# Second spline convolution of a graph network: gathered rows handed over by quads instead of halves

**Trace summary.** The page is one execution under the profiler, slowest core; times in us unless marked ns, Lnnn a source line. Parts: engine busy times, 40 slices in busy tenths (PEclk is TensorE's granted clock), DMA queues, the critical chain, the costliest instruction groups (busy, mean ns, idle before and its releaser), DMA issues. The chain is left out here.

```text
span 4832.7 us, 56801 instructions
## 1 busy us (share of the span) xinstructions
PE 2203.9 (46%) x13313; PEld 1650.5 (34%) x13314; DVE 2451.9 (51%) x5691; ACT 508.9 (11%) x1175; POOL 3063.3 (63%) x3124
## 2 busy tenths in 40 slices
PE   0155200450066665444436656745551045555676
PEld 0144100450044444334434323434441034444444
DVE  8876401561177776211117744997772033333587
ACT  2122000000011110000000013002220011111000
POOL 0677777777677776677755677716777767777100
PEclk9999999985588887555558956965555555555798
DMA  1000000000311115222220013000000020001200
GB/s 38 1 2 2 3 3 13 2 2 13 48 52 52 52 49 46 55 52 52 50 35 1 5 41 81 1 0 2 2 2 2 5 38 13 13 13 13 4 0 4
DMA packets 175820, 104.36 MB, mean 22 GB/s; under 512 B 130037, under 2 KB 137973, under 8 KB 175477
## 3 DMA queue, kind: packets, MB, share of 16 engines
q0 software_dynamic: 99584, 42.14, 7.5%
q1 hardware_dynamic: 69589, 60.21, 4.7%
q10 hardware_dynamic: 6592, 1.44, 0.1%
HBM read 79.23 MB, written 24.33 MB: 21 GB/s over the span
## 5 line engine op out<-in xcount | busy, mean ns | idle before, releaser
L184 POOL DMA_INDIRECT rec_c<-recC,row_c x416 | 448.2, 1077 | 285.4 <-DVEq L329 128.6
L184 POOL DMA_INDIRECT rec_x<-rs,row x440 | 433.1, 984 | 266.7 <-issue 136.1
L1209 POOL DMA_INDIRECT c2u<-h_tab,cdst x480 | 461.4, 961 | 182.1 <-issue 145.6
L2011 POOL DMA_INDIRECT c3u<-x_tab,cdst x480 | 468.5, 976 | 169.5 <-issue 142.0
L206 POOL DMA_INDIRECT tdst<-t_tab,dst_i x440 | 421.3, 957 | 232.4 <-issue 123.7
L1347 POOL DMA_INDIRECT m2g<-msg,posc_i x440 | 420.4, 955 | 168.8 <-issue 129.6
L184 POOL DMA_INDIRECT rec_s<-recS,row_s x416 | 407.5, 980 | 131.0 <-issue 131.0
L1411 PE MATMUL acc<-m2g,m2oh 128*128 128x64 f32 x880 | 201.9, 424 | 327.8 <-DMA m2g<-msg,posc_i 327.8
L1250 PE MATMUL c2z<-w2s,c2ut 128*128 x960 | 309.1, 479 | 23.3 <-issue 22.8
L1411 PEld LDWEIGHTS acc<-m2g,m2oh 128*128 128x128 f32 x880 | 191.8, 330 | 339.2 <-issue 339.2
L1368 DVE TENSOR_TENSOR m2oh<-m2nodes,rs 128x1024 f32<-128x1024 f32 x55 | 67.3, 1223 | 453.9 <-PE acc L1411 453.9
(11 more groups left out here) (517 smaller groups left out, 4516.1 us busy)
## 6 DMA issues: line engine op xcount, KB each, us to landing
msg<-c2m SPq DMA_DIRECT2D x60, 256.0 KB, 2.1
m2slr<-rows_d SPq DMA_DIRECT2D x55, 256.0 KB, 3.4
g2slr<-rows_d SPq DMA_DIRECT2D x55, 256.0 KB
c2u<-h_tab,cdst POOLq DMA_INDIRECT x480, 2.4
c3u<-x_tab,cdst POOLq DMA_INDIRECT x480, 2.3
m2g<-msg,posc_i POOLq DMA_INDIRECT x440, 2.4
tdst<-t_tab,dst_i POOLq DMA_INDIRECT x440
rec_x<-rs,row POOLq DMA_INDIRECT x440, 2.1
```

The lines of the kernel that those rows point to most:

```text
L184: nc.gpsimd.indirect_dma_start(out=self.table, out_offset=bass.IndirectOffsetOnAxis(ap=self.rowi[:, k:k + 1], axis=0), in_=self.recs[:, k, ...
L1209: nc.gpsimd.indirect_dma_start(out=u[:, n % 2 * HALF + k, :], out_offset=None, in_=table, in_offset=bass.IndirectOffsetOnAxis(ap=rows[:, n ...
L2011: nc.gpsimd.indirect_dma_start(out=u[:, n % 2 * HALF + k, :], out_offset=None, in_=x1_tab, in_offset=bass.IndirectOffsetOnAxis(ap=cdst[:, ...
```

**Starting point.**

| | us |
|---|---|
| median of three runs (4833.46 to 4836.16) | 4836.1 |
| the profiled execution, its time | 4834.45 |
| the profiled execution, its span | 4832.7 |
| GpSimd busy over the whole span | 3063.3 |
| VectorE busy over the whole span | 2451.9 |
| gathers of this loop, 480, busy on GpSimd | 461.4 |
| scaling `c2us`, 120, busy on VectorE | 82.2 |
| products `c2pr`, 120, busy on VectorE | 146.5 |
| sums `c2m`, 120, busy on VectorE | 229.4 |

**Reference program.**

```python
def spline_conv(x, row, col, basis, idx, W, b):
    # x: [N, Fin], W: [K, Fin, Fout], K = 125, eight corners per edge
    z = jnp.einsum('ni,kio->nko', x, W).reshape(N * K, Fout)
    gathered = z[col[:, None] * K + idx]
    msg = jnp.einsum('es,eso->eo', basis, gathered)
    out = jax.ops.segment_sum(msg, row, num_segments=N)
    deg = jax.ops.segment_sum(jnp.ones_like(msg[:, 0]), row, num_segments=N)
    return out / jnp.maximum(deg, 1.0)[:, None] + b
...
h = jax.nn.elu(spline_conv(h, row, col, basis, idx, stn1_w, stn1_b))
h = jax.nn.elu(spline_conv(h, row, col, basis, idx, stn2_w, stn2_b))
```

**Change tried.** In `cell_loop`, which makes this one convolution, the rows' arrival semaphores become four, one for each quad of the ring, and GpSimd waits for a release and issues by quads. VectorE waits for a quad's own arrival before each scaling. The release of a quad moves out of the scaling: in the loop it stands behind the multiplication of the products two quads earlier, and each quad is released by itself.

```diff
--- before.py
+++ after.py
@@ -1154,7 +1154,7 @@
             nb = 8 // na
             steps = {2: [(KS * KS * wout, 2), (KS * wout, 2), (1, wout)], 4: [(KS * KS * wout, 2), (1, wout)]}[na]
             n_it = TC // RING
-            per = 16 * HALF
+            per = 16 * QUAD
             cs = ExitStack()
             with cs:
                 u = sb(tag + "u", [P, RING, win], c=cs)
@@ -1164,7 +1164,7 @@
                 m = sb(tag + "m", [P, RING, wout], c=cs)
                 tp = pb(tag + "tp", [P, 2, QUAD, P], cs)
                 z = pb(tag + "z", [P, 2, 1024], cs)
-                got = [sem(f"{tag}got{h}", cs) for h in range(2)]
+                got = [sem(f"{tag}got{h}", cs) for h in range(4)]
                 put = [sem(f"{tag}put{h}", cs) for h in range(2)]
                 held = sem(tag + "held", cs)
                 uf = sem(tag + "uf", cs)
@@ -1202,13 +1202,13 @@
                 @block.gpsimd
                 def _(pool):
                     pool.wait_ge(indexed, 1)
-                    for n in range(2 * n_it):
+                    for n in range(4 * n_it):
                         pool.wait_ge(uf, free(n))
                         hold(held)
-                        for k in range(HALF):
+                        for k in range(QUAD):
                             nc.gpsimd.indirect_dma_start(
-                                out=u[:, n % 2 * HALF + k, :], out_offset=None, in_=table,
-                                in_offset=bass.IndirectOffsetOnAxis(ap=rows[:, n * HALF + k:n * HALF + k + 1], axis=0)).then_inc(got[n % 2], 16)
+                                out=u[:, n % 4 * QUAD + k, :], out_offset=None, in_=table,
+                                in_offset=bass.IndirectOffsetOnAxis(ap=rows[:, n * QUAD + k:n * QUAD + k + 1], axis=0)).then_inc(got[n % 4], 16)
 
                 @block.sync
                 def _(sp):
@@ -1259,7 +1259,7 @@
 
                 @block.vector
                 def _(v):
-                    v.sem_inc(uf, 2)
+                    v.sem_inc(uf, 4)
                     prepare(v, indexed, ready)
                     v.sem_inc(sd, 2)
                     v.sem_inc(zu, 2)
@@ -1267,16 +1267,16 @@
 
                     def scale(i, q, n):
 
-                        if q % 2 == 0:
-                            v.wait_ge(got[q // 2], (i + 1) * per)
+                        v.wait_ge(got[q], (i + 1) * per)
                         v.wait_ge(trd, free(n))
                         nc.vector.tensor_tensor(
                             us[:, q % 2, :, :, :], u[:, q * QUAD:(q + 1) * QUAD, None, :].to_broadcast([P, QUAD, na, win]),
                             wa[:, bass.ds(i * RING + q * QUAD, QUAD), :, None].to_broadcast([P, QUAD, na, win]),
                             ALU.mult).then_inc(sd, 1)
-                        if q % 2 == 1:
-                            v.wait_ge(sd, done(n))
-                            v.sem_inc(uf, 1)
+
+                    def release(n):
+                        v.wait_ge(sd, done(n))
+                        v.sem_inc(uf, 1)
 
                     def turn(i, last_turn):
                         for q in range(4):
@@ -1292,6 +1292,8 @@
                                 wb[:, bass.ds(i * RING + q * QUAD, QUAD), :].rearrange("p t b -> p (t b)")
                                 [:, :, None].to_broadcast([P, QUAD * nb, wout]),
                                 ALU.mult).then_inc(zu, 1)
+                            if not (last_turn and q >= 2):
+                                release(n + 2)
                             v.wait_ge(zu, done(n))
                             if q % 2 == 0:
                                 v.wait_ge(mf, free(i * 2 + q // 2))
@@ -1301,6 +1303,8 @@
 
                     scale(0, 0, 0)
                     scale(0, 1, 1)
+                    release(0)
+                    release(1)
                     with v.Fori(0, n_it - 1) as i:
                         turn(i, False)
                     turn(n_it - 1, True)
```

**Outcome.** Change in run time: -0.2%.

The changed kernel takes 4825.57 us (median of 20 runs, 4821.71 to 4828.91), the kernel before 4835.43 us in the same series (20 runs, 4833.36 to 4837.57): 9.86 us less. The ratio is 0.998 with a 95% interval of 0.9973 to 0.9987, or 6.3 to 13.1 us. The forecast was 4829.8 us, between 4825 and 4835.

The account below looks back on a forecast made before the run. GpSimd, issuing the second convolution's 480 gathers one after another, was taken as the bound, with VectorE waiting for rows. Gains of 0.6 + 2.0 + 3.7 = 6.3 us of 4836.1 gave 4829.8 us, between 4825 and 4835.

Parts of the forecast that it names:

- The outcome held likeliest: Whole kernel: time within 0.2% of before, chance 0.76, against 0.17 for faster by over 0.2% and 0.07 for slower.
- In the steady part there is nothing to remove: Second convolution's gathers on GpSimd: 25 release waits share 7.65 us, 0.31 us each, no more than the ordinary 0.30 us gap.
- The start, 0.6 us: GpSimd's first release wait, 7.29 us: only the second quad's scaling falls out of it, about 0.6 us.
- The waits for a release at the end: GpSimd's 1.17 and 3.49 us waits vanish, 4.1 us above the ordinary gap; half counted, 2 us, as slow transfers may limit.
- One quad's steps of two behind the last landing: Loop's end: next to last quad scaled as it lands, so one quad's steps stay behind the last landing, saving 3.7 us.
- VectorE's moved waits lie off the path: VectorE in the second convolution: moving its waits was given no term in the 6.3 us sum.
- The way to a slower kernel: GpSimd: 60 added waits and increments each open a 0.30 us gap, 18 us lost, 4847.8 us; chance of slower 0.07.

**Why the prediction was right, and where it was not.**

The direction and the range held: faster, 4825.57 us, 0.57 us inside 4825 to 4835. The range held by luck. The sum forecast 6.3 us and 9.86 us were measured; the largest term wasn't in it at all, and without that term the loop gains only 2.7 us (10.28 less 7.56). The outcome held likeliest, a change within 0.2% (0.76), came out at its edge: 9.86 us are 0.20%, with an interval of 0.13 to 0.27%.

The main cause is the number of semaphores on which the gathers count. With two, GpSimd was held up for 1.9 to 2.8 us ahead of the 114th, 226th, 338th and 450th gather of the loop, 8.2 us above the ordinary distance in all. With four semaphores put in alone, and arrival and release still by halves, these four gaps vanished, the loop became 7.56 us shorter (656.66 to 649.10) and the kernel 8.5 us faster (ratio 0.9981, 0.9972 to 0.999). With four semaphores by eight gathers in a row here, and four in the third convolution's loop too, the gaps vanished in both and the kernel was 14.6 us faster. The whole change shortened the loop by 10.28 us, so the semaphores are about three quarters of it.

**"In the steady part there is nothing to remove": the step that failed.** It looked only at the waits that the profile puts down to a release (28 times, 19.6 us) and was right about those. The row beside it, of waits for nothing that the profile shows, had 145.6 us in 451 times with a longest of 2.8 us, and 451 times the ordinary 0.305 us is only 137.5 us. Those 8 us, the four gaps, were taken for the engine's ordinary pace.

**The start, 0.6 us**, as one scaling falls out of GpSimd's first wait. The 17th gather starts 0.85 us sooner, so the mechanism was right. No gain by it shows: with four semaphores alone, where this wait stayed, the last rows landed at 630.84 us of the loop, with the whole change at 631.42.

**The waits for a release at the end, 2.0 us of 4.1 us counted.** They are gone, and worth nothing. The transfers were the limit: from the 449th gather's start on, the DMA engines were busy about 0.9 of the time, where they had been busy 0.2, and the last rows came a quad each 7 us whether it was issued early or late. With the release two quads later GpSimd waited 11.7 us at the end and finished issuing 12.1 us later than the changed kernel, and the last rows landed 0.8 us later. Halving this term was the right thought; all of it should have gone.

**One quad's steps of two behind the last landing, 3.7 us**, as the next to last quad is scaled as it lands. Right, a little too large: from the last landing to the next stage 18.07 us before, 14.96 us after, 3.1 us; against the 18.26 us with four semaphores alone it is 3.3 us (14.8 to 15.3 us in the four kernels in which rows arrive by quads, 18.1 to 18.3 in the four with halves). This is the part of the gain that does come from the handing over by quads.

**VectorE's moved waits lie off the path.** Right: with the release put back into the scaling the loop took 647.01 us, with the whole change 646.38.

**The way to a slower kernel, 0.30 us for each of 60 added waits and increments.** It didn't happen: with them alone in the kernel before, the loop took 655.98 us, without them 656.66.

The parts add up as 7.6 us by the semaphores, 3.3 us less behind the last landing, and 0.6 us lost in the landing, which is no more than two such traces differ by: 10.3 us in the loop. How fast the rest of each kernel ran moves the total by some us more, so that the whole change and the four semaphores alone can't be ordered by their total times (0.998 and 0.9981); the 2.7 us between them are read from the traces.

What stays open: what GpSimd waits for in such a gap, and whether the transfers of the last 32 gathers are slow because they all read one row. No run here asked either.

**What to carry to other kernels.**

Compare the row of waits that the profile puts down to nothing with its count times the ordinary distance: an excess or a longest wait far above the mean is a sign of a stall, even where no releaser has a name. A long run of gathers issued on GpSimd should count on four arrival semaphores rather than two; here that was a gain in both loops in which it was tried, with all waits left as coarse as they were. And time won where transfers are issued counts only as far as the landings follow; here handing the last piece over finer paid behind the last landing. Look too at what the gathers of empty tiles cost: here the last 32 of 480 hold no edge and set the loop's end; leaving them out wasn't tried.

**What the runs showed of the hardware that was not expected.**

- Gathers issued on GpSimd that count on two semaphores by turns of eight are held up each 112 gathers (1.9 to 2.8 us in this loop, 1.8 to 2.0 us in the third convolution's), and not when they count on four, by turns of four or of eight. It isn't the total on one semaphore: with four, each passes the count at which the gap came with two, and no gap comes at twice the distance.
- The gaps kept their places when GpSimd ran ten instructions for eight gathers (two increments) instead of nine. The Trainium skill, in "Runtime: NRT & Kernel Launch", section "Instruction fetch mechanics", says that instructions are fetched in blocks and that crossing into the next is mostly hidden; by the runs here, the gaps aren't such crossings, as their place would then have moved. The trace bears it out: between these gaps instructions are fetched (8 KB on a queue of their own) at 1419.7, 1564.2, 1707.8 and 1852.0 us before, and at 1402.4, 1535.2, 1666.9 and 1799.6 us with the added increments, while the gaps stayed at their gathers.
- The last gathers of the loop land 12 to 19 us after they are issued, a quad each 7 us, where GpSimd issues a quad each 5.0 us. From the 449th gather on, the DMA engines are busy 0.89 to 0.94 of the time at 32 GB/s, ahead of it 0.20 to 0.24 at 52 to 53 GB/s; these gathers all read the same row, which is the likely but untested reason.
